# Values of a key tile in two halves of 256 queries, in the small-head attentions of a four-layer model

**Profile.** One profiled execution on the slowest core, in us unless ns is written; L12 is line 12 of the kernel. 1 busy time (PEld: TensorE's weight loads), 2 busy tenths in 40 slices (PEclk: granted clock), 3 DMA queues, 4 the chain that ended last, 5 costly groups with the idle time before them and its releaser, 6 DMA issues. The chain is left out here.

```text
span 2261.9 us, 34088 instructions
## 1 busy us (share of the span) xinstructions
PE 2019.2 (89%) x10034; PEld 1326.5 (59%) x10034; DVE 1412.1 (62%) x2628; ACT 1161.4 (51%) x2103; POOL 368.1 (16%) x346
## 2 busy tenths in 40 slices
PE   5699988998799999999989985999999977987897
PEld 3344436776588888888567742444444423654775
DVE  4677734765655555554067778887887842725576
ACT  2266666776443333333454441666666665434543
POOL 3000004332211111110033341000000000001333
PEclk8699998999999999999989985999999998988998
DMA  3311001210000000000021204000000000000220
GB/s 131 105 30 30 22 8 60 84 56 19 13 7 8 7 7 7 7 5 3 8 92 70 70 10 126 16 16 15 15 15 15 15 1 1 1 1 21 90 77 37
DMA packets 44532, 74.75 MB, mean 33 GB/s; under 512 B 8256, under 2 KB 26360, under 8 KB 40840
## 3 DMA queue, kind: packets, MB, share of 16 engines
q1 hardware_dynamic: 44448, 73.70, 10.6%
HBM read 58.78 MB, written 13.92 MB: 32 GB/s over the span
## 5 line engine op out<-in xcount | busy, mean ns | idle before, releaser
L533 ACT ACTIVATE probs<-scoresT 128x512 f32<-128x512 f32 x768 | 429.5, 597 | 302.2 <-PE scoresT L634 296.0
L579 DVE TENSOR_REDUCE neg_max<-scores 128x1 f32<-128x512 f32 x768 | 488.7, 683 | 145.2 <-PE scores L628 143.1
L628 PE MATMUL scores<-k_stack,q_stack 96*128 96x512 f32 x768 | 344.7, 464 | 55.0 <-DMA k_stack<-scratch_k 55.0
L1038 PE MATMUL up_ps<-h_parts,w_up_parts 128*128 128x512 f32 x1200 | 320.7, 420 | 41.6 <-POOL w_down_parts L1236 31.8
L634 PE MATMUL scoresT<-q_stack,k_stack 128*128 128x512 f32 x768 | 330.1, 433 | 5.3 <-ACT probs L533 5.2
L1038 PEld LDWEIGHTS up_ps<-h_parts,w_up_parts 128*128 128x128 f32 x1200 | 240.7, 203 | 107.3 <-issue 40.4
L628 PEld LDWEIGHTS scores<-k_stack,q_stack 96*128 96x128 f32 x768 | 152.8, 199 | 240.9 <-DVE neg_max L579 163.0
L1174 DVE TENSOR_TENSOR hidden_parts<-hidden,hidden_parts 128x512 fp32r<-128x512 f32 x232 | 191.3, 846 | 79.1 <-ACT hidden_parts L1095 74.5
L634 PEld LDWEIGHTS scoresT<-q_stack,k_stack 128*128 128x128 f32 x768 | 144.6, 190 | 117.2 <-ACT probs L533 105.9
L1046 PE MATMUL down_ps<-hidden_parts,w_down_parts 128*128 128x512 f32 x792 | 207.6, 405 | 4.9 <-DVE hidden_parts L1174 4.4
L610 PE MATMUL values<-probs,v_group 128*32 128x512 f32 x1536 | 204.6, 604 | 8.2 <-ACT raw L539 4.3
(11 more groups left out here) (236 smaller groups left out, 2787.7 us busy)
## 6 DMA issues: line engine op xcount, KB each, us to landing
weights_of<-scratch_comb SPq DMA_DIRECT2D x25, 1024.0 KB, 4.7
scratch_q<-hi SPq DMA_DIRECT2D x16, 256.0 KB
scratch_k<-hi SPq DMA_DIRECT2D x16, 256.0 KB
q_stack<-scratch_q SPq DMA_DIRECT2D x16, 192.0 KB
k_stack<-scratch_k SPq DMA_DIRECT2D x16, 192.0 KB
q_stack<-scratch_q SPq DMA_DIRECT2D x32, 96.0 KB
k_stack<-scratch_k SPq DMA_DIRECT2D x32, 96.0 KB
w_up<-in_L_w SPq DMA_DIRECT2D x18, 128.0 KB
```

What stands on the lines that cost most here:

```text
L533: nc.scalar.activation(probs[:, kt, j], st_ps[:, t % 2], ACT.Exp, scale=scale).then_inc(s["exp"].sem, 1)
L579: nc.vector.tensor_reduce(neg_max[:, gp % 2, t:t + 1], sc_ps[:, t % 4], X, ALU.max, negate=True).then_inc(s["max"].sem, 1)
L628: nc.tensor.matmul(sc_ps[:, t % 4], qs[r, gp, j, qt * P:(qt + 1) * P], ks[r, gp, j], start=True, stop=True).then_inc(s["scores"].sem, 1)
L1038: mm = nc.tensor.matmul(up_ps[:, n % 4], wup[:, q, w_part, k, t * P:(t + 1) * P], hp[:, h_part, cols(c)], start=w_part + h_part == 0, stop ...
```

**Old kernel.**

| | before |
|---|---|
| median of 3 runs | 2263.38 us (2263.32 to 2264.3) |
| the profiled execution's own time | 2263.63 us |
| its span | 2261.9 us |
| busy over the span | PE 2019.2 us (89%), DVE 1412.1 (62%), ACT 1161.4 (51%), POOL 368.1 (16%) |
| 1540 to 1600 us, in layer 2's attention | PE 59.34 of 60 us, DVE 47.62, ACT 40.78, granted clock 1.00 |
| probs exponential, 128 x 512 | x768, 429.5 us busy, 597 ns each |
| neg_max reduction, 128 x 512 | x768, 488.7 us busy, 683 ns each |
| values matmul, 128 x 512 | x1536, 204.6 us busy (overlapping), 604 ns each |

**Task.**

```python
scores = jnp.einsum('bthd,bshd->bhts', qh, kh) * SCALE
p = jax.nn.softmax(scores, axis=-1)
return jnp.einsum('bhts,bshe->bthe', p, v12)
```

**Patch.** In a step TensorE now issues the values of a key tile as two parts, each over 256 of the 512 queries: after tiles 1 and 3 (the last key tile of the group before), 6 and 7, 9 and 11, 13 and 15, in place of one part after tiles 2, 6, 10 and 14. Each part has the same four weight blocks. The accumulator is cleared by the first part and closed by the second of the last key tile. ScalarE takes the eviction of the accumulator ahead of exponential 4 in place of behind it.

```diff
@@ -523,21 +523,21 @@
             def step(i, p):
                 cur = group(i, p)
                 for t in range(TILES):
-                    if cur:
-                        _, _, n = cur
-                        kt, j = t // 4, t % 4
-                        act.wait_ge(s["st"].sem, s["st"].at(TILES * n + t + 1))
-                        if j == 0:
-
-                            act.wait_ge(s["pv"].sem, s["pv"].at(KT * (n - 1) + kt + 1))
-                        nc.scalar.activation(probs[:, kt, j], st_ps[:, t % 2], ACT.Exp, scale=scale
-                                             ).then_inc(s["exp"].sem, 1)
                     if t == 4 and (at := group(i, p, -1)):
                         gi, gp, n = at
                         act.wait_ge(s["pv"].sem, s["pv"].at(KT * (n + 1)))
                         act.wait_ge(s["rawT"].sem, s["rawT"].at(n - 1))
                         nc.scalar.activation(raw[:, gp % 2], o_ps[:], ACT.Identity,
                                              bias=g.den_eps(hd)).then_inc(s["raw"].sem, 1)
+                    if cur:
+                        _, _, n = cur
+                        kt, j = t // 4, t % 4
+                        act.wait_ge(s["st"].sem, s["st"].at(TILES * n + t + 1))
+                        if j == 0:
+
+                            act.wait_ge(s["pv"].sem, s["pv"].at(KT * (n - 1) + kt + 1))
+                        nc.scalar.activation(probs[:, kt, j], st_ps[:, t % 2], ACT.Exp, scale=scale
+                                             ).then_inc(s["exp"].sem, 1)
 
             steps(act, step)
 
@@ -599,17 +599,20 @@
 
         @block.tensor
         def _(pe):
-            def values(cur, kt):
+            def values(cur, kt, part):
 
                 _, gp, n = cur
-                pe.wait_ge(s["exp"].sem, s["exp"].at(TILES * n + 4 * kt + 4))
-                if kt == 0:
+                if part == 0:
+                    pe.wait_ge(s["exp"].sem, s["exp"].at(TILES * n + 4 * kt + 4))
+                if kt == 0 and part == 0:
                     pe.wait_ge(s["raw"].sem, s["raw"].at(n))
                     pe.wait_ge(s["vg"].sem, s["vg"].at((n + 1) * PAIR))
+                q = slice(part * T // 2, (part + 1) * T // 2)
                 for j in range(4):
-                    mm = nc.tensor.matmul(o_ps[32 * j:32 * j + 32], vg[:, gp, kt, 32 * j:32 * j + 32],
-                                          probs[:, kt, j], start=kt == 0, stop=kt == KT - 1)
-                mm.then_inc(s["pv"].sem, 1)
+                    mm = nc.tensor.matmul(o_ps[32 * j:32 * j + 32, q], vg[:, gp, kt, 32 * j:32 * j + 32],
+                                          probs[:, kt, j, q], start=kt + part == 0, stop=kt + part == KT)
+                if part == 1:
+                    mm.then_inc(s["pv"].sem, 1)
 
             def step(i, p):
                 ahead, cur = group(i, p, 2), group(i, p)
@@ -650,10 +653,12 @@
                             mm = nc.tensor.transpose(rt_ps[:, qt].rearrange("p j r -> p (j r)"),
                                                      raw[:, gp % 2, qt * P:(qt + 1) * P], g.identity)
                         mm.then_inc(s["rawT"].sem, 1)
-                    if t == 2 and (at := group(i, p, -1)):
-                        values(at, KT - 1)
-                    if cur and t % 4 == 2 and t > 4:
-                        values(cur, t // 4 - 1)
+                    if t in (1, 3) and (at := group(i, p, -1)):
+                        values(at, KT - 1, t // 2)
+                    if cur and t in (6, 7):
+                        values(cur, 0, t - 6)
+                    if cur and t > 8 and t % 2:
+                        values(cur, t // 4 - 1, t % 4 // 2)
 
             steps(pe, step)
 
```

More of the change, by code:

```diff
@@ L525, in step @@
                 for t in range(TILES):
+                    if t == 4 and (at := group(i, p, -1)):
+                        gi, gp, n = at
+                        act.wait_ge(s["pv"].sem, s["pv"].at(KT * (n + 1)))
+                        act.wait_ge(s["rawT"].sem, s["rawT"].at(n - 1))
+                        nc.scalar.activation(raw[:, gp % 2], o_ps[:], ACT.Identity,
+                                             bias=g.den_eps(hd)).then_inc(s["raw"].sem, 1)
                     if cur:
@@ L534, in step @@
                                              ).then_inc(s["exp"].sem, 1)
[L535 to L540, removed]
             steps(act, step)
```

**Outcome.** The kernel now needs 0.82% more time.

| | before | after |
|---|---|---|
| median | 2263.35 us (2260.89 to 2264.3, 4 runs) | 2281.41 us (2277.45 to 2285.6, 4 runs) |
| ratio, 95% interval | | 1.0082 (1.0062 to 1.0101) |
| profiled execution, its span | 2263.63, 2261.9 us | 2281.53, 2279.7 us |

What follows compares the result with a forecast made beforehand. TensorE was taken to bound both small-head attentions: 13.9 - 1.0 + 1.3 = 14.2 us per group, 14.3 with small waits, so +18 us in 44 groups, -8 us at stage ends, about +10 us: 2273 us, range 2250 to 2300.

Steps and rivals of the forecast that it cites:

- What a half costs: In both small-head attentions, half a value burst was to cost about 0.75 us, against 1.00 us whole, 0.85 of it streaming.
- What comes back: TensorE's 1.0 us per group of waiting for exponentials after bursts was to go almost entirely, as exponentials keep up.
- The ends of the stages: In each small-head attention's last two groups, about 0.5 us of 3.1 was to go in 16 key tiles: -8 us.
- The sum: +0.4 us in each of 44 groups with both kinds of scores, +18 us, less 8 us at the ends: about +10 us.
- The way to the other side: Faster, chance 0.22: a half at 0.65 us by overlapping its neighbours, 44 groups at 13.5 us, 2237 us with the tails.

**Why the prediction was right.**

The forecast was slower, 2273 us (2250 to 2300); it measured 2281.4 us. Its direction and mechanism held, and the size came out 8 us above the middle.

**Main cause.** TensorE pays 0.33 us each time it leaves the score matmuls, which use all 128 columns of the array, for the value matmuls, which run as four groups of 32 columns, and comes back. The change doubles these visits from 4 to 8 per group of 16 tiles, 4 x 0.33 = 1.3 us more, of which 0.8 us comes back as waits for exponentials that go; a group takes 14.37 us in place of 13.91.

Five runs beside the changed kernel bear on the price. With the two halves issued together, so that there are twice as many matmuls but as many visits, the kernel took 2268.0 us, and its interval (0.9998 to 1.0030 of before) includes no change. With a third buffer for the transposed scores, which takes most waits for exponentials away, halves took 2271.9 us and whole bursts 2247.4 us; the whole bursts kept other waits there (13.6 us per group for 12.8 us of work), so these 24.5 us are less than the full price of the visits, 44 x 1.3 = 58 us. And with the values as one matmul over all 128 columns (head 0's exponentials for every head, so the other heads' values are left out) a half's visit fell from 0.76 to 0.43 us, a whole one's from 1.19 to 0.87 us, and halves became the faster form, 2165.7 against 2207.0 us. It isn't the number of matmuls in a visit that differs, since sixteen in one visit cost no more than eight, and it isn't the values' operand type, which stayed the same over the full array.

Which part of a visit in the 32-column form takes the 0.33 us isn't shown. The Trainium skill, in "TensorEngine Tiling (Array Packing)", section "Key Properties", says that changing the tiling mode drains TensorE. The trace agrees with that rule, without showing the drain itself, and puts the round trip at 0.33 us at the granted clock of 1.00 in this stretch.

**What a half costs.** Forecast 0.75 us, from a burst's 1.00 us taken as 0.85 of streaming and a fixed rest. Measured 0.76 us. The 0.85 was an estimate; with the values over all 128 columns, where nothing stands beside the streaming, a whole burst's visit took 0.87 us and a half's 0.43.

**What comes back.** Forecast: nearly all of the 1.0 us per group that TensorE waits for exponentials goes, because ScalarE gets its work in even portions. Measured: weight loads of the transposed scores held by exponentials fell from 131 to 21 in 300 us. TensorE's own work is 32 x 0.235 + 8 x 0.76 + 0.6 = 14.2 us per group and the group takes 14.4, so some 0.2 us of waiting is left, where the forecast had 0.1. It lies behind the eviction of the accumulator, which ScalarE does once a group ahead of exponential 4: the transposed score matmul that waits there starts 0.35 us after the one ahead, and the values 0.42 us after it, in place of 0.235 and 0.32. By the traces that order is still the better one: with the eviction put back behind exponential 4, the first half of the new group waited for it, a group took 14.6 us, and the kernel 2288.7 us.

**The ends of the stages.** These are the last two groups of each attention, which have no scores ahead. This was the term that was mis-sized. Forecast: 0.5 us less for each of 16 key tiles (a key tile is four tiles and their values), -8 us. Measured: 12.57 us down to 11.76 us per group, 0.8 us in each of four, -3 us. Three key tiles in four do shrink, from 3.1 to 2.7 us (2.9 us for the one with transposes), but the one with the eviction doesn't: it went from 3.29 to 3.49 us in layer 2's ends and to 3.35 us in layer 0's. Without scores ahead nothing covers the eviction: the transposed score matmul behind it starts 1.00 us after the one ahead, where beside scores it was 0.35 us.

**The sum.** Forecast +18 - 8 = +10 us. The traces give 44 x 0.46 - 3 = +17 us from groups and ends, +18.1 us from the stages' own spans, and the medians +18.1 us. Of the 8 us that were missed, some 3 lie in the groups (+0.46 in place of +0.4 us each) and some 5 in the ends of the stages. The two errors are small and don't cancel: both make the kernel slower than forecast.

**The way to the other side** was that a half's entry and exit overlap its neighbours' columns, so that a half costs 0.65 us. The steps around a half (0.32 and 0.34 us, as around a whole burst) show that nothing of it overlaps.

**What to carry to other kernels.**

Price the visits, not the matmuls: when small column-tiled matmuls stand among matmuls that use the whole array, count how often TensorE goes over and back, and read the price from three steps of the timeline, the one into the burst, the one out of it and the one after, less two ordinary steps. Splitting a burst to feed a waiting engine pays only if the waits it removes (here 0.8 of 1.0 us per group) exceed the new visits (here 4 x 0.33 us); another buffer removed part of the same waits without a visit, and the kernel took 2247.4 us.

**What the runs showed that was not expected.**

With the values over all 128 columns, halves took 2165.7 us where about 2180 had been expected. The group went to 220 x 16 / 298 = 11.8 us (298 tiles from 1480 to 1700 us), the low end of the 11.8 to 12.2 us that were expected, and VectorE, not TensorE alone, is then close to its limit. That kernel's busy times from 1540 to 1600 us, behind the window's 60.00 us in the order PE, PEld, DVE, ACT, POOL:

```profile
1540.00:1600.00 60.00, 59.63 (x270) 47.84 (x269) 57.23 (x118) 47.52 (x87) 2.99 (x10) 1.00 0.08 18
```

From 1540 to 1600 us the profile has TensorE busy for 59.34 of 60 us before and 60.00 of 60 after. It looked full in both, although before 1.0 us of each group's 13.9 was waiting: only the steps between starts showed it, since the modelled ends (0.40 us after the start, where the next matmul starts after 0.235) cover gaps of a tenth or two of a microsecond.
